# Edge lists compacted in fewer steps on GpSimd, with pauses at the layers' turns, and turned one layer earlier

**Trace summary.** One profiled execution on the slowest core, in us unless ns is written; L12 is line 12 of the kernel. 1 busy time (PEld: TensorE's weight loads), 2 busy tenths in 40 slices (PEclk: granted clock), 3 DMA queues, 4 the chain that ended last, 5 costly groups with the idle time before them and its releaser, 6 DMA issues. The chain is left out here.

```text
span 1304.1 us, 18797 instructions
## 1 busy us (share of the span) xinstructions
PE 985.0 (76%) x6064; PEld 617.0 (47%) x6064; DVE 891.4 (68%) x2176; ACT 528.9 (41%) x1067; POOL 700.0 (54%) x832
## 2 busy tenths in 40 slices
PE   1289989989989899799546665665666656657997
PEld 1168845635645555345434443443444433324654
DVE  2879966755545556646638888888888888875343
ACT  1289922111111111101346666666666656633210
POOL 3100069998999910145137777777777777750000
PEclk9975579989999999899676667678767767658999
DMA  6100052000000000100154333333333333327111
GB/s 158 32 2 1 1 172 80 1 9 11 1 9 0 5 20 16 29 1 2 55 154 129 110 111 112 110 113 113 108 113 111 106 113 112 108 81 170 49 47 29
DMA packets 52588, 88.04 MB, mean 68 GB/s; under 512 B 12719, under 2 KB 38710, under 8 KB 52247
## 3 DMA queue, kind: packets, MB, share of 16 engines
q0 software_dynamic: 19920, 52.57, 13.9%
q1 hardware_dynamic: 30086, 32.72, 9.2%
q10 hardware_dynamic: 2492, 1.61, 0.5%
HBM read 71.10 MB, written 15.76 MB: 67 GB/s over the span
## 5 line engine op out<-in xcount | busy, mean ns | idle before, releaser
L1654 POOL DMA_INDIRECT counts_all<-kv_d,early_buf x391 | 376.8, 964 | 148.9 <-issue 146.5
L1050 PE MATMUL bank<-counts_all,parts 125*128 (+2 forms) x1750 | 347.1, 357 | 27.1 <-DVE parts L1221 14.3
L1050 PEld LDWEIGHTS bank<-counts_all,parts 125*128 125x128 f16 x1750 | 160.3, 98 | 200.4 <-DVE parts L1221 17.6
L1838 PE MATMUL bank<-counts_all 125*128 125x128 f16 x1218 | 127.4, 280 | 44.8 <-ACT counts_all L1940 44.2
L1838 PEld LDWEIGHTS bank<-counts_all 125*128 125x128 f16 x1218 | 105.2, 129 | 85.0 <-ACT counts_all L1940 83.5
L1853 PE MATMUL bank<-counts_all,parts 128*128 128x272 f16 x609 | 126.1, 361 | 5.5 <-DVE counts_all L1703 5.5
L1749 DVE TENSOR_TENSOR counts_all<-counts_all,bank 128x512 f32<-128x512 f32 x104 | 71.2, 685 | 80.4 <-DMA counts_all<-kv_d,early_buf 79.8
L1827 PE MATMUL bank<-rel_rows,ident_h 104*128 104x512 f16 x104 | 54.8, 526 | 83.0 <-ACT away L1930 60.3
L714 PE MATMUL bank<-parts 128*125 128x125 f16 x625 | 102.7, 323 | 11.8 <-DVE parts L633 11.8
L1930 ACT ACTIVATE away<-bank,lane_bias 125x512 f16<-125x512 f32 x170 | 109.1, 681 | 1.0 <-PE bank L1827 0.7
L1695 DVE TENSOR_TENSOR parts<-bank,early_buf 128x1012 f16<-128x1012 f32 (+1 forms) x104 | 105.6, 1015 | 0.0
(11 more groups left out here) (338 smaller groups left out, 1558.0 us busy)
## 6 DMA issues: line engine op xcount, KB each, us to landing
counts_d<-counts_all SPq DMA_DIRECT2D x1, 6835.9 KB
counts_all<-kv_d,early_buf POOLq DMA_INDIRECT x391
counts_all<-counts_d SPq DMA_DIRECT2D x1, 4785.2 KB
counts_all<-kv_d SPq DMA_DIRECT2D x25, 128.0 KB, 2.2
kv_d<-counts_all SPq DMA_DIRECT2D x6, 448.0 KB
counts_all<-counts_d SPq DMA_DIRECT2D x3, 683.6 KB
q_d<-counts_all SPq DMA_DIRECT2D x1, 1562.5 KB
x<-in_x SPq DMA_DIRECT2D x6, 250.0 KB
```

What stands on the lines that cost most here:

```text
L1050: last = T.matmul(agg_ps[p][:, 0:w], pin[:, s, part, :], counts[:, s, bass.ds(b * BLK, w)], start=(s + part == 0), stop=(s + part == NT))
L1654: G.indirect_dma_start(out=out_rows, out_offset=None, in_=table_d, in_offset=bass.IndirectOffsetOnAxis(ap=index, axis=0)).then_inc(signal, 16)
L1838: last = T.matmul(pick_ps[n % DEEP][:, k * C:(k + 1) * C], ohT[n % DEEP][:, tile - GTILES[n][0], k, :], Q[:, tile, part, :], start=(tile = ...
```

**Old kernel.**

- time, median of 3: 1308.03 us (1306.63 to 1308.83)
- profiled execution: 1306.19 us, span 1304.1 us
- mean granted TensorE clock: 0.819
- busy: PE, DVE, ACT, POOL: 985.0, 891.4, 528.9, 700.0 us
- GpSimd's first and second half of the lists: start at 173.6 and 315.6 us
- GpSimd's last step on `att_rel`, begun / next GpSimd work: 590.77 (15.89 long) / 634.35 us
- TensorE idle at the turns 0-1, 1-2, 2-3, 3-4: 5.96; 1.87 + 2.06; 2.79 + 1.58; 7.38 + 1.62 us

**Reference program.**

```python
edge_index = jnp.stack([src, dst])
# four SAGE layers: agg = segment_sum(x[src], dst) * inv_deg
#   h = agg @ Wl[l].T + bl[l] + x @ Wr[l].T;  x = relu(layernorm(h))
x = _layernorm(x + _L0_gnn_ref(x, edge_index, ...))
# one message layer: mean over edges of x[src] @ W.T + b, relu
x = _layernorm(x + _L1_gnn_ref(x, edge_index, edge_weight, ...))
# attention over the edges, 8 heads, two batch norms, feed-forward
x = _layernorm(x + _L2_gnn_ref(x, src, dst, ...))
# one more mean aggregation with a projection
x = _layernorm(x + _L3_gnn_ref(x, edge_index, ...))
```

**Change tried.** The rows become 192 instead of 208 positions, the margin 27 instead of 34, and the shift has 6 bits instead of 7. The shift still to be made is kept in the upper part of the same number as the code of the entry, so that one array is moved instead of two. GpSimd waits for the first block sum of the second layer before the second half, for that of the third layer before its moves, and for that of the message layer before `att_rel`. The transposes and the copies from PSUM now stand at the start of the fourth layer (`sage_res`, l = 3) instead of the message layer (l = 4). The list areas in SBUF are slightly larger. The count of steps up to the transposes falls from 256 to 194.

```diff
--- before.py
+++ after.py
@@ -55,9 +55,11 @@
 E2 = E - N
 CHE = -(-E2 // LANES)
 CROWS, CROWG = 98, 4
-MARGIN = 34
-SPAN = 208
+MARGIN = 27
+SPAN = 192
+SHIFTS = 6
 CODE = 4096.0
+SHIFT_UNIT = 4096.0 * 2 ** SHIFTS
 
 
 def tile_edge(t, side):
@@ -210,7 +212,8 @@
 
         early_buf = sb("early_buf", [128, 4096], fp16)
         PAIRW = 2 * (SPAN + 2)
-        AREA = 2 * PAIRW
+        AREA = 2 * (CH + 4)
+        assert CH + 4 >= max(PAIRW, CROWS * CROWG)
         list_area = lambda i: early_buf[:, i * AREA:(i + 1) * AREA].bitcast(fp32)
         pairs = lambda i: list_area(i)[0:CROWS, 0:PAIRW].rearrange("p (g j) -> p g j", g=2)
         kept_at = 4 * AREA
@@ -224,7 +227,7 @@
         att_src = list_area(2)[:, 0:CROWS * CROWG].bitcast(i32)
         att_rel = list_area(3)[:, 0:CH]
         list_step = sem("list_step")
-        ROWS_STEPS, LOAD_STEPS = 256, 2
+        ROWS_STEPS, LOAD_STEPS = 194, 2
         list_load = sem("list_load")
         lists_turned = sem("lists_turned")
         by_lane_ready = sem("by_lane_ready")
@@ -909,15 +912,16 @@
                                 step.run(G.tensor_tensor(of[:, :, 0:n], of[:, :, 0:n], of[:, :, n:2 * n], ALU.add))
 
                         def add_faults(of):
-                            fold(of, SPAN, 13)
-                            seen = faults[0:CROWS, 0:26].rearrange("p (g j) -> p g j", g=2)
-                            step.run(G.tensor_tensor(seen, seen, of[:, :, 0:13], ALU.add))
+                            fold(of, SPAN, 12)
+                            seen = faults[0:CROWS, 0:24].rearrange("p (g j) -> p g j", g=2)
+                            step.run(G.tensor_tensor(seen, seen, of[:, :, 0:12], ALU.add))
 
                         for half in range(2):
                             p0, p1, p2, p3 = [pairs(i) for i in range(4)]
                             a, b_, c_, d_ = [v[:, :, 0:SPAN] for v in (p0, p1, p2, p3)]
                             if half:
                                 load_lists(pool, step, half)
+                                pool.wait_ge(SEMS["agg_done"], at("agg_done", 1, 0, 1))
                             pool.wait_ge(list_load, 16 * 6 * (half + 1))
                             step.done(G.tensor_copy(p0[:, :, 0:SPAN + 1], p0.bitcast(i32)[:, :, 0:SPAN + 1]))
                             step.run(G.tensor_copy(b_, p1.bitcast(i32)[:, :, 0:SPAN]))
@@ -934,19 +938,17 @@
                             step.run(G.iota(d_, pattern=[[8 * CROWS, 2], [1, SPAN]], base=8 * CROWS * 2 * half - MARGIN,
                                             channel_multiplier=8, allow_small_or_imprecise_dtypes=True))
                             step.run(G.tensor_tensor(d_, d_, a, ALU.subtract))
-                            step.run(G.tensor_scalar(a, a, CODE, None, ALU.mult))
-                            step.run(G.tensor_tensor(b_, b_, a, ALU.add))
                             step.done(G.tensor_scalar(a, d_, 0.0, None, ALU.is_ge))
                             step.run(G.tensor_scalar(c_, c_, 1.0, None, ALU.is_lt))
                             step.run(G.tensor_tensor(c_, c_, a, ALU.mult))
                             step.run(G.tensor_scalar(a, d_, float(LANES), None, ALU.is_lt))
                             step.run(G.tensor_tensor(c_, c_, a, ALU.mult))
+                            step.run(G.memset(c_[:, :, SPAN - 1:SPAN], 0.0))
                             step.done(G.tensor_tensor(b_, b_, c_, ALU.mult))
                             step.run(G.tensor_tensor(a[:, :, 0:SPAN // 2], c_[:, :, 0:SPAN // 2], c_[:, :, SPAN // 2:SPAN], ALU.add))
-                            fold(a, SPAN // 2, 13)
-                            for n_, m_ in ((6, 7), (3, 3), (1, 2), (1, 1)):
-                                step.run(G.tensor_tensor(a[:, :, 0:n_], a[:, :, 0:n_], a[:, :, m_:m_ + n_], ALU.add))
-                            step.run(G.tensor_tensor(a[:, :, 0:1], a[:, :, 0:1], a[:, :, 6:7], ALU.add))
+                            fold(a, SPAN // 2, 3)
+                            step.run(G.tensor_tensor(a[:, :, 0:1], a[:, :, 0:1], a[:, :, 1:2], ALU.add))
+                            step.run(G.tensor_tensor(a[:, :, 0:1], a[:, :, 0:1], a[:, :, 2:3], ALU.add))
                             step.run(G.tensor_scalar(a[:, :, 0:1], a[:, :, 0:1], -float(LANES), None, ALU.add))
                             step.run(G.tensor_tensor(a[:, :, 0:1], a[:, :, 0:1], a[:, :, 0:1], ALU.mult))
                             seen = faults[0:CROWS, 26:28].rearrange("p (g j) -> p g j", g=2)
@@ -956,35 +958,37 @@
                                             allow_small_or_imprecise_dtypes=True))
                             step.run(G.tensor_tensor(d_, a, d_, ALU.subtract))
                             step.run(G.tensor_tensor(d_, d_, c_, ALU.mult))
-                            for bit in range(6, -1, -1):
-                                to = a if bit == 6 else c_
-                                step.run(G.tensor_scalar(to, d_, float(2 ** bit), float(2 ** (6 - bit)), ALU.is_ge, ALU.mult))
-                                if bit < 6:
-                                    step.run(G.tensor_tensor(a, a, c_, ALU.add))
-                                if bit:
-                                    step.run(G.tensor_scalar(c_, d_, float(2 ** bit), float(2 ** bit), ALU.is_ge, ALU.mult))
-                                    step.run(G.tensor_tensor(d_, d_, c_, ALU.subtract))
-                            for bit in range(7):
-                                k, top = 2 ** bit, float(2 ** (6 - bit))
-                                step.run(G.tensor_scalar(c_, a, top, None, ALU.is_ge))
+                            step.run(G.tensor_scalar(a, d_, CODE, None, ALU.mult))
+                            step.run(G.tensor_tensor(b_, b_, a, ALU.add))
+                            for bit in range(SHIFTS - 1, -1, -1):
+                                step.run(G.tensor_scalar(a, d_, float(2 ** bit), 0.5 ** (bit + 1) - 2.0 ** bit, ALU.is_ge, ALU.mult))
+                                step.run(G.tensor_tensor(d_, d_, a, ALU.add))
+                            step.run(G.tensor_scalar(d_, d_, 2.0 ** SHIFTS * SHIFT_UNIT, None, ALU.mult))
+                            step.run(G.tensor_tensor(b_, b_, d_, ALU.add))
+                            if half == 1:
+                                pool.wait_ge(SEMS["agg_done"], at("agg_done", 2, 0, 1))
+                            for bit in range(SHIFTS):
+                                k, top = 2 ** bit, float(2 ** (SHIFTS - 1 - bit)) * SHIFT_UNIT
+                                step.run(G.tensor_scalar(c_, b_, top, None, ALU.is_ge))
                                 step.run(G.tensor_tensor(d_, c_, b_, ALU.mult))
                                 step.run(G.tensor_tensor(b_, b_, d_, ALU.subtract))
+                                step.run(G.tensor_scalar(d_, d_, -top, 0.0, ALU.add, ALU.max))
                                 step.run(G.tensor_tensor(b_[:, :, 0:SPAN - k], b_[:, :, 0:SPAN - k], d_[:, :, k:SPAN], ALU.add))
-                                if bit < 6:
-                                    step.run(G.tensor_tensor(c_, c_, a, ALU.mult))
-                                    step.run(G.tensor_tensor(a, a, c_, ALU.subtract))
-                                    step.run(G.tensor_scalar(c_, c_, -top, 0.0, ALU.add, ALU.max))
-                                    step.run(G.tensor_tensor(a[:, :, 0:SPAN - k], a[:, :, 0:SPAN - k], c_[:, :, k:SPAN], ALU.add))
                             if half == 0:
                                 step.run(G.tensor_copy(kept, b_[:, :, 0:LANES]))
 
                         rows = [pairs(i)[:, :, 0:LANES] for i in (0, 2, 3, 1)]
-                        for dst_rows_, src_rows_, codes, spare in ((rows[0], rows[1], kept, rows[1]), (rows[2], rows[3], rows[3], kept)):
+                        row_term = pairs(1)[:, :, LANES:LANES + 1]
+                        for half in range(2):
+                            dst_rows_, src_rows_, codes, spare = ((rows[0], rows[1], kept, rows[1]), (rows[2], rows[3], rows[3], kept))[half]
                             step.run(G.tensor_scalar(dst_rows_, codes, -1600.0, 1.0 / CODE, ALU.add, ALU.mult))
                             step.run(G.tensor_scalar(dst_rows_, dst_rows_, MAGIC, None, ALU.add))
                             step.run(G.tensor_scalar(dst_rows_, dst_rows_, -MAGIC, None, ALU.add))
                             step.run(G.tensor_scalar(spare, dst_rows_, -CODE, None, ALU.mult))
                             step.run(G.tensor_tensor(src_rows_, spare, codes, ALU.add))
+                            step.run(G.iota(row_term, pattern=[[8 * CROWS, 2], [0, 1]], base=8 * CROWS * 2 * half - MARGIN,
+                                            channel_multiplier=8, allow_small_or_imprecise_dtypes=True))
+                            step.run(G.tensor_tensor(dst_rows_, dst_rows_, row_term.to_broadcast([CROWS, 2, LANES]), ALU.add))
                         assert step.n == ROWS_STEPS, step.n
 
```

(3 more changed lines are left out.)

**After the run.** The edit saved 0.76% of the run time.

The changed kernel takes 1296.95 us (median of 4, 1296.42 to 1297.86) against 1307.33 us for the kernel before in the same comparison (median of 4, 1304.57 to 1308.83): ratio 0.9924, 95% interval 0.9905 to 0.9942. The profiled execution took 1296.84 us, its span is 1294.5 us.

The account below looks back on a forecast made before the run. TensorE's waits for VectorE's last parts at layer turns were taken as the bound; 1.6, 1.9 and 1.6 us saved at the first three (5.1 us), less 0.5 us for the checks, gave 1303.3 us, range 1300.0 to 1306.0.

Parts of the forecast that it names:

- what is on the path: Whole kernel: list work is off the path; VectorE's last parts at the layer turns set the end; transposes move for nothing.
- where the chain begins: First three turns: excess counted on VectorE's chain as 0.90 + 0.74, 0.82 + about 1.1, 0.8 + about 0.8 us.
- The sum: First three turns: stretched VectorE work of 1.6, 1.9 and 1.6 us, saved in full, 5.1 us.
- the clock: After the first turn: a shorter wait might spare ten slow matmuls (4.56 us), up to 3 us; none counted.
- The slower case that was feared: Fourth layer: list checks stretch VectorE beyond its slack in two or three blocks, some 8 us, for 1311 us; slower 0.04.
- the 0.5 us that were taken off for them: Fourth layer: 0.5 us off the gain for list checks, as VectorE idles only 1.5 us a block there.

**Why the gain was twice the forecast.**

**What it was.** The main cause of the gain is that GpSimd no longer works beside VectorE shortly before and while TensorE waits for VectorE, at the first three passages from one layer to the next. By the end of the third passage the kernel is 10.71 us ahead in the trace (454.69 us before, 443.98 us after), more than the 9.60 us by which the spans differ. The old list code, unchanged except for three pauses that keep it out of these passages, is 11.23 us ahead at the same place (443.46 us). The new list code with its work pushed into the first two passages is only 4.38 us ahead (450.31 us), and 2.80 us of that come from the third layer and passage (85.49 us instead of 88.29 us), where GpSimd was idle in that kernel too. So what counts is when GpSimd works. The fewer steps are one way to get it out of the passages: without any pause they alone leave the kernel 4.26 us ahead (450.43 us), 2.81 us of it at the third passage, before which GpSimd is through. The layer in which the lists are turned had no part in it.

**Right: what is on the path.** The forecast held that the list work itself is off the path, that only the passages count, that TensorE always waits there longer than what is saved, that the lists are ready in time, and that the transposes cost nothing in either place. GpSimd waits 35.66 us for ScalarE's copies in the changed kernel, and with transposes and copies back at the message layer alone the kernel took 1297.06 us, as the changed one (1296.95 us).

**Wrong: where the chain begins.** This is the step that failed. The sum took 1.6, 1.9 and 1.6 us of stretched VectorE work off the three passages, 5.1 us. VectorE's last parts, which end a passage, are ready at 277.05, 365.91 and 454.20 us before and at 272.48, 357.99 and 443.49 us after the change. They are 4.57 us earlier at the first passage. TensorE was 5.55 us ahead behind the first passage (a matmul of the second layer that starts at 289.54 us before starts at 283.99 us now) and 7.92 us behind the second, so VectorE brought 2.37 and 2.79 us more there, 9.73 us in all. The excess was counted only from the normalisation of the last full block of 500 nodes. But the block ahead of it is on the same chain, since VectorE goes on to the last blocks without any idle time for TensorE's data. At the third passage of the kernel before (L1218 and L1221 are the last operations of the block ahead, L1186 the first of the last blocks):

```profile
438.42 1.44 DVE L1218 TENSOR_TENSOR z<-z,lnb 125x512 f32<-125x512 f32 x1
441.17 1.18 DVE L1221 SCALAR_TENSOR_TENSOR parts<-u,alpha,parts 125x512 f16<-125x512 f32 x1 [1.31 <-ACT u L1148]
442.28 0.34 DVE L1186 SCALAR_TENSOR_TENSOR shared<-bank,inv_alpha,inv_deg 128x125 f32<-128x125 f32 x1
```

L1218 takes 0.69 us and L1221 0.75 us when GpSimd is idle, so this earlier block is 0.75 + 0.43 = 1.2 us late, and L1186 of the last blocks follows without a wait. With the 1.6 us that were counted this is the 2.79 us measured. At the second passage the block ahead was 0.43 us late. At the first, the chain reaches back further still. Where the count began, at the multiplication by the norm's weights, VectorE was already 2.58 us later than in the changed kernel (268.39 and 265.81 us): 1.16 us from the blocks before that, 0.70 us in the block ahead and 0.72 us in the preparation of the edge counts' inverse (L1178, L1183 in the changed kernel). The last operation of the chain was stretched by 0.36 us as well and was not counted. Both operations before, then after:

```profile
262.67 0.94 DVE L1178 TENSOR_SCALAR inv_deg<-inv_deg 128x125 f32<-128x125 f32 x1
276.34 0.71 DVE L1221 SCALAR_TENSOR_TENSOR parts<-u,alpha,parts 125x128 f16<-125x128 f32 x1 [0.67 <-ACT u L1148]
```

```profile
260.81 0.22 DVE L1183 TENSOR_SCALAR inv_deg<-inv_deg 128x125 f32<-128x125 f32 x1
272.13 0.35 DVE L1226 SCALAR_TENSOR_TENSOR parts<-u,alpha,parts 125x128 f16<-125x128 f32 x1 [0.67 <-ACT u L1153]
```

**Wrong, and smaller: the clock.** The forecast named the slow sums behind the first passage, up to 3 us, and left them out, because it took the idle time before them to stay above 4 us. As more was taken off that wait than was counted, it fell to 1.69 us, and the granted clock stayed at 1.00 where it had been 0.57 from 274 to 280 us. The ten sums took 2.46 instead of 4.56 us, but most of this difference had been hidden, because the last two of the ten wait for VectorE's last parts in any case. At the second and third passages of both kernels, and at the first of the changed one, the next layer's first matmul starts 0.49 us after those parts are ready; at the first passage of before it starts 0.86 us after them. So the slow clock cost 0.37 us there, 0.39 us in the eight short matmuls behind it (the sums go on after 0.84 instead of 0.45 us) and 0.2 us in the fifty sums behind those (10.95 instead of 10.74 us): 1.0 us. When the new list code was made to work across the first passage, one idle stretch of 4.80 us came back, and with it ten sums in 4.45 us. The Trainium skill ("TensorE: Matmul & The Clock Gate", What's actually happening) says that a gate sets the clock to one of two levels by how busy the engine has lately been. The trace agrees: windows wholly at one level show 1.00 (268 to 280 us of the changed kernel) or 0.50 (544 to 550 us of before), and the 0.57 is a window with mostly the lower one.

**The account closes.** 9.73 us on VectorE's chain and 1.0 us of the clock are the 10.71 us. The 5.6 us that the forecast of 5.1 us lacks are 4.2 us in the blocks ahead of the counted ones (2.58, 0.43 and 1.18 us), 0.4 us in the last operation of the first passage, and the clock.

**The slower case that was feared** (GpSimd's checks in the fourth layer stretching VectorE beyond its slack) did not come, nor did the 0.5 us that were taken off for them: that layer and its passage took 94.86 us before and 94.88 us after. But the case exists. With the old list code and its pauses the 67 us of moves fell into the fourth layer, which with its passage then took 100.63 us, and that kernel ended at 1302.15 us. In the changed kernel everything heavy is done before the fourth layer, since the steps are fewer and narrower, and the pauses have room. Without pauses, the same steps gave 1299.63 us.

**Luck behind the layers.** The message layer is 1.27 us shorter after the change (86.96 and 85.69 us), and nothing ties this to the change. Behind the wait at the fourth passage the first eight sums ran slowly in every trace (3.23 to 3.52 us), and how long the clock stays at its lower level then differs from trace to trace. In the kernel before:

```profile
549.55 14.15 PE L1050 MATMUL bank<-counts_all,parts 125*128 125x500 f16 x52 [1.62 <-DVE parts L1242]
```

These 52 sums took 14.15 us before and 12.87 us in the changed kernel, and 11.17, 12.55, 12.84 and 13.06 us in the four experiments, while the rest of the message layer took 72.8 us in all six. Why the clock came back sooner or later was not tried.

**Left open.** From the attention to the end the changed kernel takes 2.36 us longer (667.59 and 669.95 us). The traces of all four experiments have 669.3 to 670.4 us for that rest, also that of the old list code with pauses, whose code from the turning on is that of before. So it is not the new list code. The one trace of before has a span 1.4 us below the median span of that kernel's 15 later runs (1304.1 and 1305.5 us), so it may merely be a short one; this was not tried. The two kernels whose GpSimd works at the first passages are 5.0 and 5.5 us behind the changed one in their profiled executions, but 3.1 and 2.7 us in the medians. Their traces are of the second slowest of 6 runs and the slowest of 4; what their shorter runs did otherwise, no trace shows.

**What to carry to other kernels.**

Work on an engine that is off the path is not free if it shares something with an engine that is on the path for part of the time: look at the passages where the chain changes hands, and compare one operation's length with and without the neighbour. Place the side work inside the stretches with slack by waiting for an event of the main chain, and check the slack of each stretch, since it differs (enough in layers one to three, about 1.5 us a block in the fourth). When summing a chain, follow it back to the last place where its engine had idle time for data, not to the start of the last block. If an idle stretch is shortened or split, price the clock too, but only the part of the slow work that the next wait does not hide.

**What the runs showed of the hardware.**

Which of VectorE's operations GpSimd stretches depends on where they read. In the fourth layer of the old list code with pauses, the same instruction (L1211; L1214 in the changed kernel, where GpSimd is mostly idle then) has two forms, one that reads PSUM and one that reads SBUF. One line's instructions: count, shortest, median and longest ns, first and last start, form.

```profile
L1211 DVE TENSOR_SCALAR z<-bank,mv,rstd x21: 401/402/410, 440.9 to 520.1; 125x128 f32<-125x128 f32 x21
L1211 DVE TENSOR_SCALAR z<-u,mv,rstd x20: 340/586/1221, 467.1 to 526.2; 125x128 f32<-125x128 f32 x20
```

```profile
L1214 DVE TENSOR_SCALAR z<-bank,mv,rstd x25: 401/403/411, 441.4 to 525.8; 125x128 f32<-125x128 f32 x25
L1214 DVE TENSOR_SCALAR z<-u,mv,rstd x20: 337/343/348, 467.1 to 521.0; 125x128 f32<-125x128 f32 x20
```

From PSUM it takes 402 ns with GpSimd busy (14.11 of the 15 us from 475 us on) and 403 ns without; from SBUF 586 ns in the median and up to 1221 ns, against 343 ns. The Trainium skill ("SBUF — State Buffer", SBUF: two separate sides) says that VectorE and GpSimd share one pair of ports under an exclusive lock, which VectorE needs in its two-port modes or for two SBUF inputs (for these only against a GpSimd operation that reads SBUF). The trace agrees: the multiplication by the norm's weights (L1217 of before), with two SBUF inputs, goes from 0.69 to 1.59 us beside GpSimd, and the form that reads PSUM stays as it is.

TensorE's slow start behind an idle stretch was seen after 3.56 us (eight sums in 3.27 us), 4.80, 5.96 and 7.38 us (eight sums in 3.52 us), and not after 2.79 us or less (eight sums in 1.87 us). How long it lasts differs: behind the same wait at the fourth passage (7.38 to 8.07 us, then 1.62 to 1.91 us) the same 52 sums took 11.17 to 14.15 us in the six traces.
